# The output projection of a gated cross-attention kernel in plain F32

### What is the reference?

```python
def xattn(x, context, Wq, Wkv, null_kv, Wout, ln_scale, ln_bias):   # x (16,128,256), context (16,128,512)
    q = split_heads(x @ Wq)                      # 16 heads of 64, INNER = 1024
    k, v = split(split_heads(context @ Wkv))
    k, v = concat(null_key, k), concat(null_value, v)
    attn = softmax(q * 64 ** -0.5 @ k.T)
    out = (attn @ v).reshape(b, -1, 1024)
    out = einsum('bnf,fd->bnd', out, Wout)       # Wout (1024, 256): the output projection
    return layernorm(out, 1e-6) * ln_scale + ln_bias

x = x + tanh(g_xattn) * xattn(layernorm(x), ctx_2048, ...)
x = x + tanh(g_ffn) * ffn(layernorm(x), w_gate, w_up, w_down)   # quantised feed-forward
```

### What does the change do?

`wout` is one F32 tile, loaded by one DMA directly; a `wout_pad` tile keeps the memory layout, and `oT` is one F32 tile. The projection makes one plain F32 matmul where it made three F32R ones. ScalarE still writes `oT` from PSUM, with the bias; VectorE's low part is gone, and TensorE waits for ScalarE's semaphore. The two `wout` pieces are no longer staged and split at the start.

```diff
@@ -195,7 +195,8 @@
         craw = sb("craw", [P, KC, TG])
         wk = [sb(f"wk{i}", [P, KC, INNER], F32R) for i in range(2)]
         wq = [sb(f"wq{i}", [P, KD, INNER], F32R) for i in range(2)]
-        wout = [sb(f"wout{i}", [P, KF, D], F32R) for i in range(2)]
+        wout = sb("wout", [P, KF, D])
+        sb("wout_pad", [P, KF, D])
         fraw = sb("fraw", [P, 3, NBK, WBLOCK])
         fint = sb("fint", [P, NBK, WBLOCK], I16)
         fs = sb("fs", [P, 2, NBK])
@@ -222,7 +223,7 @@
         stack[0] = late
         probs = sb("probs", [P, 2, 2, 4, S])
         pT = sb("pT", [P, 2, 2, 4, S])
-        oT = [sb(f"oT{i}", [P, KF, TG], F32R) for i in range(2)]
+        oT = sb("oT", [P, KF, TG])
         late.close()
 
         stack[0] = late = ExitStack()
@@ -321,7 +322,7 @@
         keys_max, total_done = sem("keys_max"), sem("total_done")
         rinv_done, norm_done = sem("rinv_done"), sem("norm_done")
         pt_done, pt_copied = sem("pt_done"), sem("pt_copied")
-        pv_done, ot_hi, ot_lo = sem("pv_done"), sem("ot_hi"), sem("ot_lo")
+        pv_done, ot_ready, wout_in = sem("pv_done"), sem("ot_ready"), sem("wout_in")
 
         half_ready = sem("half_ready")
         ln1_root, ln2_root = sem("ln1_root"), sem("ln2_root")
@@ -367,7 +368,6 @@
         pieces = [([w[:, k, :] for w in wq], wq_r[:, k, :], SCALE, None) for k in range(KD)]
         pieces += [([w[:, k, :] for w in wk], wkv_r[:, k, 0:INNER], 1.0, None) for k in range(KC)]
         pieces += [([w[:, k, :] for w in wv], wkv_r[:, k, INNER:], 1.0, None) for k in range(KC)]
-        pieces += [([w[:, 4 * j:4 * j + 4, :] for w in wout], wout_r[:, 4 * j:4 * j + 4, :], 1.0, 4) for j in range(2)]
         NPC = len(pieces)
         READY_Q, READY_K, READY_V = KD, KD + KC, KD + 2 * KC
 
@@ -518,6 +518,7 @@
                     sp.wait_ge(ctx_lo, 1)
                     sp.dma_start(craw[:, :, :], ctx[1, :, :, :]).then_inc(ctx_in, 16)
 
+            sp.dma_start(wout[:, :, :], wout_r).then_inc(wout_in, 16)
             for m in range(3):
                 sp.dma_start(fraw[:, m, :, :].rearrange("p n w -> p (n w)").rearrange(
                     "p (j h) -> p j h", j=(KI, KI, 2)[m]), fw_r[m]).then_inc(fraw_in[m], 16)
@@ -668,15 +669,15 @@
                 elif kind[0] == "F":
                     last = weight_transposes(int(kind[1]), bk)
                 else:
+                    if isinstance(g, int) and g == 0:
+                        pe.wait_ge(wout_in, 16)
                     for b in range(GB):
                         last_group = isinstance(g, int) and g == NG - 1
                         o = bank[0][:, 0:D] if last_group and b else bk[:, b * D:(b + 1) * D]
                         for k in range(KF):
                             if b == 0 and k % 2 == 0 and k >= KF - 4:
-                                pe.wait_ge(ot_lo, g * NP + k // 2 + 1)
-                            for i, (a, w) in enumerate(TERMS):
-                                last = mm(o, oT[a][:, k, b * S:(b + 1) * S], wout[w][:, k, :],
-                                          start=(k == 0 and i == 0), stop=(k == KF - 1 and i == len(TERMS) - 1))
+                                pe.wait_ge(ot_ready, g * NP + k // 2 + 1)
+                            last = mm(o, oT[:, k, b * S:(b + 1) * S], wout[:, k, :], start=k == 0, stop=k == KF - 1)
                         if last_group and b == 0:
                             last.then_inc(w_first, 1)
 
@@ -711,7 +712,7 @@
             def values(g, p):
                 wait(pe, pt_copied, 2 * (g * NP + p) + 2)
                 if 0 < p < NP - 1:
-                    pe.wait_ge(ot_lo, g * NP + p)
+                    pe.wait_ge(ot_ready, g * NP + p)
                 if isinstance(g, int) and g == NG - 1 and p == NP // 2:
                     unit_read(g, FINAL.index("V11"))
                 for u in range(4):
@@ -912,11 +913,11 @@
 
                 nc.scalar.activation(null_exp[:, p % 2, h, :], nmax[:, p % 2, h, :], ACT.Exp).then_inc(exp_done, 1)
 
-            def out_high(g, p):
+            def out_values(g, p):
                 wait(act, pv_done, g * NP + p + 1)
 
-                nc.scalar.activation(oT[0][:, 2 * p:2 * p + 2, :], value_bank(p)[:, :].rearrange("p (c t) -> p c t", t=TG),
-                                     ACT.Identity, bias=ncol[:, 1:2]).then_inc(ot_hi, 1)
+                nc.scalar.activation(oT[:, 2 * p:2 * p + 2, :], value_bank(p)[:, :].rearrange("p (c t) -> p c t", t=TG),
+                                     ACT.Identity, bias=ncol[:, 1:2]).then_inc(ot_ready, 1)
 
             def ctx_high(n, units_before):
                 act.wait_ge(ctx_in, (n + 1) * 16)
@@ -973,12 +974,12 @@
                         exps(g, p + 1, 1)
                     run(ahead[1:] if final else ahead[2:])
                     if p:
-                        out_high(g, p - 1)
+                        out_values(g, p - 1)
                     run(behind)
                 if not final:
                     exps(g + 1, 0, 0)
                 run(mid)
-                out_high(g, NP - 1)
+                out_values(g, NP - 1)
                 if not final:
                     exps(g + 1, 0, 1)
                 run(tail)
@@ -1273,13 +1274,6 @@
                 dve.wait_ge(pt_done, 2 * (g * NP + p) + h + 1)
                 V.tensor_copy(pT[:, p % 2, h, :, :],
                               transposed(p, h)[:, :].rearrange("p (u s) -> p u s", u=4)).then_inc(pt_copied, 1)
-
-            def out_low(g, p):
-                dve.wait_ge(ot_hi, g * NP + p + 1)
-                V.scalar_tensor_tensor(out=oT[1][:, 2 * p:2 * p + 2, :],
-                                       in0=value_bank(p)[:, :].rearrange("p (c t) -> p c t", t=TG), scalar=ncol[:, 1:2],
-                                       in1=oT[0][:, 2 * p:2 * p + 2, :].bitcast(F32), op0=ALU.add,
-                                       op1=ALU.subtract).then_inc(ot_lo, 1)
 
             def weight_scales(m):
 
@@ -1436,8 +1430,6 @@
                     if p + 1 < NP:
                         for h in range(2):
                             inverse_sums(g, p + 1, h)
-                    if p:
-                        out_low(g, p - 1)
                     if final:
                         beside(p)
                     run(behind)
@@ -1445,7 +1437,6 @@
                     for h in range(2):
                         maxima(g + 1, 0, h)
                 run(mid)
-                out_low(g, NP - 1)
                 if not final:
                     inverse_sums(g + 1, 0, 0)
                 run(tail[:1])
```

### Where does the old version spend its time?

One profiled execution on the slowest core, in us unless ns is written; L12 is line 12 of the kernel. 1 busy time (PEld: TensorE's weight loads), 2 busy tenths in 40 slices (PEclk: granted clock), 3 DMA queues, 4 the chain that ended last, 5 costly groups with the idle time before them and its releaser, 6 DMA issues. The chain is left out here.

```text
span 555.5 us, 10768 instructions
## 1 busy us (share of the span) xinstructions
PE 511.7 (92%) x3936; PEld 456.7 (82%) x3936; DVE 403.6 (73%) x910; ACT 311.6 (56%) x961; POOL 150.3 (27%) x153
## 2 busy tenths in 40 slices
PE   2989999999999999999999999999979999608898
PEld 2978989988998998899899889887857878405897
DVE  5747877566656755765566576888766979999896
ACT  4744543644364263346334436446588469898992
POOL 2310511231221223123114113224323739910000
PEclk9989999999999999999999999999999999958899
DMA  8942000200110110011011001005001000100033
GB/s 313 305 141 78 1 1 28 69 2 1 57 38 0 57 38 0 0 59 35 0 57 38 0 1 40 1 2 171 2 19 39 1 1 0 40 0 1 1 113 114
DMA packets 18494, 25.85 MB, mean 47 GB/s; under 512 B 1233, under 2 KB 15825, under 8 KB 18465
## 3 DMA queue, kind: packets, MB, share of 16 engines
q1 hardware_dynamic: 18208, 25.17, 13.5%
q0 software_dynamic: 256, 0.30, 0.4%
HBM read 21.27 MB, written 4.19 MB: 46 GB/s over the span
## 5 line engine op out<-in xcount | busy, mean ns | idle before, releaser
L1708 POOL TENSOR_TENSOR probs<-probs,rinv 128x512 f32<-128x512 f32 x64 | 66.4, 1043 | 210.9 <-DVE rinv L1270 210.9
L910 ACT ACTIVATE probs<-bank,nmax 128x128 f32<-128x128 f32 x256 | 90.8, 380 | 25.1 <-DVE nmax L1262 25.1
L656 PE MATMUL bank<-wv,ctxT 128*128 128x512 f32 x384 | 95.0, 404 | 1.9 <-ACT qk L884 1.9
L656 PEld LDWEIGHTS bank<-wv,ctxT 128*128 128x128 f32 x384 | 72.2, 191 | 20.5 <-issue 2.4
L648 PE MATMUL bank<-ctxT,wk 128*128 128x256 f32 x672 | 89.0, 282 | 0.0
L648 PEld LDWEIGHTS bank<-ctxT,wk 128*128 128x128 f32 x672 | 83.6, 188 | 0.0
L880 ACT ACTIVATE qk<-bank 128x256 f32<-128x256 f32 (+1 forms) x60 | 24.0, 401 | 95.5 <-PE bank L648 92.8
L1274 DVE COPY pT<-bank 128x512 f32<-128x512 f32 x64 | 41.1, 684 | 42.4 <-PE bank L708 42.2
L910 ACT ACTIVATION_READ_ACCUMULATOR probs<-bank,nmax 128x1 f32 x256 | 56.6, 221 | 0.0
L648 PE MATMUL bank<-xnT,wq 128*128 128x256 f32 x336 | 51.9, 290 | 0.1
L678 PE MATMUL bank<-wout,oT 128*128 128x256 f32 x384 | 47.5, 282 | 0.9 <-DVE oT L1279 0.9
(11 more groups left out here) (169 smaller groups left out, 921.0 us busy)
## 6 DMA issues: line engine op xcount, KB each, us to landing
craw<-in_ctx SPq DMA_DIRECT2D x8, 512.0 KB, 3.5
stage<-in_L_xattn_Wkv SPq DMA_DIRECT2D x8, 512.0 KB, 9.5
xa<-in_x SPq DMA_DIRECT2D x8, 256.0 KB, 2.8
xr<-in_x SPq DMA_DIRECT2D x8, 256.0 KB, 3.1
x_scratch<-y SPq DMA_DIRECT2D x7, 256.0 KB, 2.2
x2all<-x_scratch SPq DMA_DIRECT2D x1, 1536.0 KB, 7.0
xres<-x_scratch SPq DMA_DIRECT2D x6, 256.0 KB, 2.9
out<-yout SPq DMA_DIRECT2D x6, 256.0 KB, 2.2
```

What stands on the lines that cost most here:

```text
L656: last = mm(bk[:, :], ctxT[a][:, k, b * S:(b + 1) * S], wv[w][:, k, h * 512:(h + 1) * 512], start=(k == 0 and i == 0), stop=(k == KC - 1 a ...
L910: nc.scalar.activation(probs[:, p % 2, h, u, :], score_bank[p % 2][h][:, u * S:(u + 1) * S], ACT.Exp, bias=nmax[:, p % 2, h, u:u + 1], acc ...
L1708: G.tensor_tensor(probs[:, p % 2, h, :, :], probs[:, p % 2, h, :, :], rinv[:, p % 2, h, :].rearrange("p (u o) -> p u o", o=1).to_broadcast ...
```

### How fast was the old version?

| | before |
|---|---|
| median of 3 executions | 559.54 us (557.16 to 560.11) |
| profiled execution, span | 555.5 us |
| TensorE matmul busy | 511.7 us, 92% |
| TensorE weight load busy | 456.7 us, 82% |
| VectorE busy | 403.6 us, 73% |
| ScalarE busy | 311.6 us, 56% |
| GpSimd busy | 150.3 us, 27% |
| output projection, L678, 384 matmuls | 47.5 us busy, 282 ns mean of one |

### What was predicted before the run?

TensorE was taken to bound the kernel where the change acts. Projection +13 us, start -1.5 and last pair -1.5 summed to +10 us, so 569.5 us, range 564 to 574, with chance 0.88 of slower.

### What happened to the run time?

Slower: a run takes 0.94% more time than it did.

| | before | after |
|---|---|---|
| median of 4 executions each, same series | 558.38 us (557.16 to 560.11) | 562.78 us (562.62 to 564.10) |
| profiled execution, span | 555.5 us | 560.8 us |
| output projection, matmul busy | 47.5 us, 384 instructions | 56.8 us, 256 instructions |
| TensorE busy | 511.7 us | 520.2 us |
| VectorE busy | 403.6 us | 379.5 us |

The changed kernel is slower: the ratio to before is 1.0094, 95% interval 1.0070 to 1.0118. That is 5.3 us by the ratio and 4.4 us by the two medians; the spans of the profiled executions differ by 5.3 us. The forecast was 569.5 us (564 to 574).

What follows compares the result with a forecast made beforehand.

Steps and rivals of the forecast that it cites:

- What bounds the kernel: In the stretch 230 to 285 us TensorE sets the pace, busy all 55.00 us; VectorE's 32 subtractions have slack.
- The cost of plain F32: Output projection: 256 plain F32 columns take 237 ns an instruction; 7.6 us a pair, 1.8 more, eight times 14.4 us.
- a smaller fixed part: Output projection: the instructions' fixed part may be smaller than taken, so 13 us in place of 14.4.
- The start: VectorE splits wout before the first maximum, TensorE idles 1.85 us before 34.22; without the split 1.5 us gained.
- The last pairs: Last pair's projection waits for one oT writer, not two, about 1 us; part of its extra time hides behind VectorE.
- The strongest rival: Projection: plain F32 instructions stream one column per cycle, 3.9 us, 15 us less in all, near 542 us; faster: chance 0.08.

### Why the forecast had the right sign and the wrong size

**The main cause.** The kernel became slower because TensorE, which is busy without a gap at the full clock in the attention, needs 6.99 us for a projection in plain F32 (32 instructions of 218.5 ns) and needed 5.79 us for it with three F32R products (48 of 121 ns). Seven pairs with 1.2 us each and the last with 1.1 make 9.5 us. With three F32R matmuls put back in the changed kernel, on other operands of the same shapes, it took 552.85 us in place of 562.78, and the stretch from the first projection to the feed-forward stage was 9.1 us shorter: all of it is on the path. Against the 9.5 us the start gives back 3.1 us (1.5 of idle time and 1.6 of low clock behind it) and a vanished wait 1.2, and 5.3 us remain in the span (ratio 1.0094, 1.0070 to 1.0118).

**What bounds the kernel: right.** TensorE was named as what sets the pace, and VectorE's 32 subtractions as work with slack. VectorE lost 24.1 us of busy time. With the subtractions and their waits put back in the changed kernel it took 564.08 us, a ratio to before of 1.0095, the same within the intervals, and a pair still took 48.53 us.

**The cost of plain F32: right in kind, too large.** The forecast said that a plain F32 matmul is two instructions, each at half the pace of F32R a column. Two instructions were right, and the pace nearly so. The Trainium skill, page "FP8 and Floating Point Precision", section "TensorE Precision Notes", says that true FP32 makes four passes through the array; this trace agrees, with 437 ns for 256 columns in two instructions, where four times 256 columns at 2.4 GHz are 427 ns. The step that failed is the price taken from that: 256 plain F32 columns should take as long as 512 F32R columns, 237 ns. They take 218.5. The difference is that an F32R instruction does not move at one cycle a column, as its own two sizes say: 121 ns for 256 columns and 237 for 512 are 0.453 ns a column and 5 ns beside, 9% over the 0.417 ns of a cycle. Plain F32 has no such surplus: with the matmuls cut in two, 113 ns for 128 columns against 218.5 for 256, so 0.824 ns a column, 1.8 times F32R and not twice. Nor were the plain F32 transposes a measure, on which the forecast leaned: they take 121 ns for 128 columns, a projection instruction of 128 columns 113. The page "TensorE: Matmul & The Clock Gate" of the Trainium skill, section "Wait — 56ns, not 53.3ns?", gives 215.7 ns from start to start for back-to-back matmuls of 512 columns at the full clock; the F32R instructions here, each with new weights, take 237, and the measurement decides. At 237 ns the eight pairs come to 14.4 us; for a smaller fixed part the forecast took this down to 13, by a guess that no row priced. The measured term is 9.5 us. This is the largest miss, 3.5 us.

**The start: the wait right, the clock missed.** The forecast counted 1.5 us of TensorE idle time given back, since the split of `wout` on VectorE had held back the first maximum; the idle time shrank from 1.85 to 0.34 us, 1.5 us. It did not see what hung on that idle time. Behind it the granted clock had fallen to 0.50, and the four V units had taken 12.9 us; now it stays at 1.00, and they take 11.4. That is 1.6 us more. With the idle time of the kernel before filled by 14 matmuls of no use, the clock stayed at 1.00, the V units took 11.4 us, and the time went from 558.77 to 556.37 us (ratio 0.9970, 0.9947 to 0.9993, so 1.7 us by the ratio). With the split put back in the changed kernel, idle time, low clock and V units of 12.97 us returned together, and the kernel took 566.68 us in place of 562.78. The page "TensorE: Matmul & The Clock Gate" of the Trainium skill, section "HAM oscillation — how this bites in real kernels", tells of a matmul kernel in which each wait for data, longer than the 1.85 us here, makes the next matmuls start at half clock. The trace of the kernel before and that with the split put back agree in the low clock, 0.50 behind 1.85 us and behind 3.40 us of idle time, but the first V matmuls behind the gap still ran at 1.00: the clock fell about 1 us after they began in the one and about 0.5 us in the other. The clue was in the rows of the kernel before: 48 V matmuls took 13.00 us at 34.22 us, and 24 of them 5.84 us later on, which makes 11.7.

**The last pairs: about the right size, in the wrong place.** The forecast gave 1 us to the vanished wait for `oT` in the last pair, and half a microsecond to extra time hidden behind VectorE. The wait was in the next-to-last pair and took about 1.2 us there, as much as plain F32 adds, so that its projection took 7.08 us before and 7.10 after. Put back in the changed kernel it cost only 0.7 us, since the slower matmuls ahead of it cover a part. In the last pair both halves of the projection grew by 0.53 us, and the feed-forward stage's first matmuls start 5.07 us later, the full sum of the rows: nothing was hidden.

**The strongest rival** was that a plain F32 instruction streams one column a cycle, 121 ns for 256 columns, and the time ends near 542 us. It fell: such an instruction took 218.5 ns. The sum of the forecast with the measured terms (projection, idle time, clock, vanished wait) is 9.5 - 1.5 - 1.6 - 1.2 = +5.2 us, where it said 13 - 1.5 - 1.5 = +10.

### What carries over to other kernels?

Where TensorE is the bound, as here, count what it pays first: one plain F32 matmul of 256 columns took 437 ns against 362 for three F32R ones, and the 24 us of subtractions that it took off VectorE gave nothing back but one wait. Price an instruction by the slope between two sizes of its own kind, not by one size of another kind: the term was a small difference of two large times, so that 18.5 ns too much on an instruction of 218.5 made 14.4 us of 9.5. And where a change removes an idle time of TensorE, compare the same matmuls right behind it and later on; if they are slower behind it, the clock is part of the price.

### What did the runs show of the hardware?

- An F32R instruction with 128x128 weights takes 121 ns for 256 columns and 237 ns for 512, 0.453 ns a column at a granted clock of 1.00. A plain F32 instruction, two to a matmul, takes 113 ns for 128 columns and 218.5 for 256, 0.824 ns a column. Why F32R lies 9% over a cycle a column and plain F32 does not was not tried.
- An idle time of 1.85 us, on an engine that had been busy from 20 us on, was followed by a granted clock of 0.50 and cost 1.6 us behind it, nearly as much as itself. Idle times of 0.34 us (there, in the changed kernel) and of 1.41 us (before 404.41 us, in the kernel before) were not: the clock stayed at 1.00 behind them. The fall came only after the engine had started again, at 34.22 us: the clock is 1.00 up to 35.25 us and 0.61 in the quarter of a microsecond after that.
- Executions already differ in the first 20 us, by up to as much as the smaller terms here: the 48 matmuls of the first projection into `qk` take 7.74 us in the profiled execution of before and 8.67 in that of the filled kernel, whose program is the same up to there; the next group starts at 20.03 and 20.69 us.
